# A fused conditioning, ternary-weight feed-forward kernel: four W_proj units written as bf16 and widened to fp32r by DMAs, with their products two slots later, and three squared hidden layers rounded to fp32r by DMAs

## What was changed

Units p2, p3, p4 and p5 (`WIDE`) get their `final` written over `w_raw` as bf16, and a DMA of the GpSimd queue writes them from there into `w2t` as fp32r. TensorE runs the product of such a unit two slots later than before: p2 in slot 9, p3 in slot 11 ahead of fc7, p4 in slot 14 ahead of p6, p5 in slot 15 ahead of p7. For hidden layers 3, 4 and 5 (`CAST`) ScalarE no longer writes `h_hi`; a DMA of the GpSimd queue makes it from `h`, and VectorE computes `h_lo` four slots after the layer's unit instead of two. There is one more buffer of `h`. GpSimd issues all these DMAs and the additions of fourth powers one after the other, in the order of the new loop.

```diff
-    A_BUFS, H_BUFS, H4_BUFS, HILO_BUFS, Z_BUFS = 4, 3, 3, 5, 3
+    A_BUFS, H_BUFS, H4_BUFS, HILO_BUFS, Z_BUFS = 4, 4, 3, 5, 3
+    WIDE, WIDE_LAG = [2, 3, 4, 5], 2
+    CAST = [3, 4, 5]
+    def widened(u):
+        return UNITS[u][0] == "proj" and UNITS[u][1] in WIDE
+    def products_in(slot):
+        late = slot - WIDE_LAG
+        return ([late] if late >= 0 and widened(late) else []) + ([slot] if not widened(slot) else [])
+    def lows_in(slot):
+        return [k for k in range(NP) if unit_of("fc", k) + (4 if k in CAST else 2) == slot]
...
-            for k in range(1, NP - 1):
+            def add_fourth_power(k):
                 pool.wait_ge(h4_ready, k + 1)
                 if k > 1:
                     pool.wait_ge(h4_added, 16 * (k - 1))
                 pool.dma_start(flat(h4_sum, 0), flat(h4, k), accum_op=ALU.add).then_inc(h4_added, 16)
+            def round_hidden(k):
+                pool.wait_ge(h_ready, k + 1)
+                if k >= HILO_BUFS:
+                    pool.wait_ge(out_mm, k - HILO_BUFS + 1)
+                pool.dma_start(flat(h_hi, k), flat(h, k)).then_inc(h_hi_cast[k], 16)
+            def widen(u):
+                k = UNITS[u][1]
+                pool.wait_ge(w_final, finals_by(u, 0))
+                pool.dma_start(w2t[:, k, :, :].rearrange("p j d -> p (j d)"), w_raw[:, u, :]).then_inc(w_wide[k], 16)
+            for u in range(NU):
+                for k in hidden_in(u - 1):
+                    if k in CAST:
+                        round_hidden(k)
+                    if 0 < k < NP - 1:
+                        add_fourth_power(k)
+                if widened(u):
+                    widen(u)
...
                     relu(k)
                     square(k)
-                    high(k)
+                    if k not in CAST:
+                        high(k)
                     fourth_power(k)
...
             def final(u):
...
-                if u < NU - SPLIT:
+                if widened(u):
+                    nc.vector.tensor_tensor(tiles(w_raw[:, u, :], u), digit, shared_level(u), ALU.mult).then_inc(w_final, 1)
+                elif u < NU - SPLIT:
...
             def low(k):
                 dve.wait_ge(h_ready, k + 1)
-                dve.wait_ge(h_hi_ready, k + 1)
+                if k in CAST:
+                    dve.wait_ge(h_hi_cast[k], 16)
+                else:
+                    dve.wait_ge(h_hi_ready, rounded_by_act(k))
...
-                for k in hidden_in(u - 2):
+                for k in lows_in(u):
                     low(k)
...
-                    pe.wait_ge(w_final, finals_by(u, j))
+                    if widened(u):
+                        pe.wait_ge(w_wide[k], 16)
+                    else:
+                        pe.wait_ge(w_final, finals_by(u, j))
...
-                kind, k = UNITS[u]
-                if kind == "fc":
-                    first_product(k)
-                else:
-                    if k == NP - 2:
-                        sum_squares()
-                    second_product(k)
+                for v in products_in(u):
+                    kind, k = UNITS[v]
+                    if kind == "fc":
+                        first_product(k)
+                    else:
+                        if k == NP - 2:
+                            sum_squares()
+                        second_product(k)
```

More of the change, by code:

```diff
@@ L71, in width, with rounded_by_act @@
         return FC if UNITS[u][0] == "fc" else T
+    WIDE, WIDE_LAG = [2, 3, 4, 5], 2
[7 more added lines that the diff above has]
+        return [k for k in range(NP) if unit_of("fc", k) + (4 if k in CAST else 2) == slot]
+    def rounded_by_act(k):
+        return sum(q not in CAST for q in range(k + 1))
     def finals_by(u, j):
@@ L169, in build_adaln_ffn @@
         w_final = sem("w_final")
+        w_wide = {k: sem(f"w_wide{k}") for k in WIDE}
+        h_hi_cast = {k: sem(f"h_hi_cast{k}") for k in CAST}
         z_mm = sem("z_mm")
@@ L255, in relu @@
                 if k >= Z_BUFS:
-                    act.wait_ge(h_hi_ready, k - Z_BUFS + 1)
+                    act.wait_ge(h_ready, k - Z_BUFS + 1)
+                    act.wait_ge(h_hi_ready, rounded_by_act(k - Z_BUFS))
                 nc.scalar.activation(flat(z_relu, k), flat(z_ps, k), ACT.Relu, scale=1.0 / GAIN).then_inc(relu_done, 1)
```

## The program it belongs to

```python
def ternary(w):                       # groups of 64 along a row, made from bf16 weights
    scale = clip(mean(abs(wg)), 1e-8)
    return clip(round(wg / scale), -1, 1) * scale
y = x^T @ W_cond[subject] + bias[subject]         # per batch entry
h = square(relu(y @ ternary(W_fc).T))             # 512 -> 2048
hn = h * rsqrt(mean(square(h)) + eps)
out = x + hn @ ternary(W_proj).T                  # 2048 -> 512
```

## Where the time went without the edit

| | before |
|---|---|
| time, median of 3 runs | 68.68 us (68.04 to 69.12) |
| profiled execution: its time, its span on the slowest core | 69.03 us, 67.2 us |
| PE busy, share of the span | 52.1 us, 78% |
| DVE busy | 52.9 us, 79% |
| ACT busy | 42.2 us, 63% |
| POOL busy | 15.7 us, 23% |
| DVE / ACT / PE busy in 30 to 40 us | 9.70 / 9.72 / 7.92 us |
| DVE / ACT / PE busy in 40 to 50 us | 9.86 / 9.41 / 9.16 us |
| DVE / ACT / PE busy in 50 to 60 us | 9.90 / 9.32 / 9.20 us |
| mean busy share of the 16 DMA engines in 30 to 60 us | 0.49, 0.32, 0.30 by 10 us |

### Its profile

How to read it: one execution, slowest core, us unless ns; L and a number is a source line. 1 busy time by engine, 2 the same in 40 slices (tenths; PEclk the granted TensorE clock), 3 DMA queues, 4 the chain that set the end, 5 groups by cost and what they waited for, 6 DMA issues and landing times.

```text
span 67.2 us, 874 instructions; the slowest of 8 cores (64.3 to 67.2 us)
## 1 busy us (share of the span) xinstructions
PE 52.1 (78%) x281; PEld 40.1 (60%) x281; DVE 52.9 (79%) x105; ACT 42.2 (63%) x67; POOL 15.7 (23%) x32
## 2 busy tenths in 40 slices
PE   2999401999169999793959997997997998999800
PEld 1334100999049998581848595695695974698500
DVE  4659912259999929889899999999999999993350
ACT  3400000238368199999999989979999999930000
POOL 3999993000000000050013050310130040004000
PEclk9999965557975799999999999999999999999999
DMA  0597999999999999989703508053035026000034
GB/s 0 152 160 180 149 136 155 177 196 184 157 154 160 161 171 185 195 138 207 134 5 69 87 15 141 0 93 63 5 57 99 10 41 115 0 0 0 0 133 179
DMA packets 4020, 7.16 MB, mean 107 GB/s; under 512 B 560, under 2 KB 560, under 8 KB 4016
## 3 DMA queue, kind: packets, MB, share of 16 engines
q0 software_dynamic: 3168, 5.77, 53.5%
q1 hardware_dynamic: 704, 1.08, 7.0%
q10 hardware_dynamic: 144, 0.26, 1.1%
HBM read 9.21 MB, written 0.52 MB: 145 GB/s over the span
## 4 chain that ended last, share of the span: by engine, by line
issue 22%; DMA 20%; PE 18%; ACT 17%; DVE 16%; POOL 1%; POOLq 1%; DVEq 1%; ACTq 0%
DMA w_raw<-w_units 14%; PE z_ps L464 8%; DMA h_sum<-h 5%; PE mean_ps L450 5%; DVE w_abs L309 3%; ACT z_relu L257 3%; ACT h_hi L270 3%; ACT h L264 3%; ACT w_raw L250 3%; PE acc_ps L478 3%; PE acc_ps L513 3%; DVE w1t L324 3%; DVE w_raw L318 2%; DVE y_lo L346 2%; DVE h_lo L340 2%
## 5 line engine op out<-in xcount | busy, mean ns | idle before, releaser
L464 PE MATMUL z_ps<-y_hi,w1t 128*128 128x256 f32 x64 | 18.3, 318 | 0.0
L250 ACT ACTIVATE w_raw<-w_raw 128x1024 int16<-128x1024 bf16 x16 | 16.8, 1057 | 1.9 <-DVE w_raw L318 1.9
L464 PE MATMUL z_ps<-y_lo,w1t 128*128 128x256 f32 x64 | 16.7, 295 | 0.0
L235 POOL DMA_DIRECT2D h_sum<-h x6 | 5.4, 904 | 38.4 <-ACT h L276 30.6
L246 ACT CAST level<-mean_ps 128x256 bf16<-128x256 f32 (+1 forms) x16 | 7.5, 469 | 10.4 <-PE mean_ps L450 10.4
L478 PE MATMUL acc_ps<-w2t,h_hi 128*128 128x512 f32 x32 | 13.5, 421 | 0.3 <-DVE w2t L324 0.3
L464 PEld LDWEIGHTS z_ps<-y_hi,w1t 128*128 128x128 f32 x64 | 13.1, 205 | 0.8 <-issue 0.2
L464 PEld LDWEIGHTS z_ps<-y_lo,w1t 128*128 128x128 f32 x64 | 13.0, 204 | 0.2
L478 PE MATMUL acc_ps<-w2t,h_lo 128*128 128x512 f32 x32 | 12.6, 395 | 0.0
L318 DVE TENSOR_TENSOR w_raw<-w_raw,level 128x1024 uint16<-128x1024 uint16 x16 | 11.1, 692 | 0.5
L324 DVE TENSOR_TENSOR w1t<-w_raw,level 128x1024 fp32r<-128x1024 int16 x8 | 9.8, 1221 | 0.0
(11 more groups left out here) (53 smaller groups left out, 51.0 us busy)
## 6 DMA issues: line engine op xcount, KB each, us to landing
w_raw<-w_units POOLq DMA_DIRECT2D x16, 256.0 KB, 15.7
h_sum<-h POOLq DMA_DIRECT2D x6, 256.0 KB, 3.4
x_sb<-x SPq DMA_DIRECT2D x1, 512.0 KB, 6.3
out<-x_sb SPq DMA_DIRECT2D x2, 256.0 KB, 2.1
cond_all<-cond ACTq DMA_DIRECT2D x1, 256.0 KB, 3.5
small_sb<-small SPq DMA_DIRECT2D x1, 35.0 KB, 3.3
```

Source lines behind the costliest of these rows:

```text
L235: pool.dma_start(flat(h4_sum, 0), flat(h4, k), accum_op=ALU.add).then_inc(h4_added, 16)
L250: nc.scalar.activation(w_raw[:, u, :].bitcast(I16), w_raw[:, u, :], ACT.Tanh, scale=-CODE).then_inc(digit_ready, 1)
L464: mm = nc.tensor.matmul(z_ps[:, k % 2, j, :], w1t[:, k, t, j * P:(j + 1) * P], part[:, t, :], start=(t == 0 and part is y_hi), stop=(t == ...
```

## Forecast, written ahead of the run

VectorE, ScalarE and TensorE were taken as near their limits together from 33 to 61 us. VectorE's 2.1 us saving is given back and the tail adds 1.5 us: 70.2 us, lowered to 69.9 us for ScalarE's saving; range 66.9 to 72.4 us.

## Measured

Slower: a run takes 18.8% more time than it did.

The changed kernel takes 80.88 us, median of 4 runs (80.33 to 81.14), against 68.83 us of the kernel before (68.04 to 69.12). That is 12 us more. Some executions of either kernel run longer, with a lower clock on the cores of one die, and the ratio without them is 1.188, with a 95% interval of 1.174 to 1.203 (the medians above give 1.175). The forecast was 69.9 us, with a range that ended at 72.4 us.

What follows compares the result with a forecast made beforehand.

Steps and rivals of the forecast that it cites:

- What VectorE and ScalarE save: Finals and roundings removed: four finals at 0.69 instead of 1.22 us save VectorE 2.1 us; three roundings save ScalarE 1.9 us.
- Which widening is late: Slot 11: p3 lands near 52 us, its product runs ahead of fc7's, layer 7 comes about 2 us later, returning 2.1 us.
- The tail: After p4 lands near 57 us, four W_proj products (7.5 us) and row sums (about 0.5 us) remain: 1.5 us more.
- The other side, 66.6 us: DMAs issued early land in 2 to 3 us, TensorE never waits, VectorE's 2.1 us reaches the end; over 2% faster: 0.25.

## Review

### Why the prediction was wrong

**The main cause.** The weights of unit p2, finished by VectorE at 36.2 us, were sent to be widened only at 44.3 us, because GpSimd issues in order and first had to issue two additions of fourth powers, each of which waits for the landing of the one before (one every 3.9 us). TensorE, in order too, waited 5.4 us for p2 and later 2.9 us for p4, and with each of these pauses its clock went to half for several microseconds. With nothing changed but the order in which GpSimd issues the DMAs, the kernel took 72.4 us instead of 80.9 us: this order is 8.5 of the 12 us. With p4 and p5 also back in VectorE's hands and in their old slots it took 68.9 us beside 68.8 us of the kernel before: the rest goes with the widening of p4 and p5 and their late products in the tail.

**What VectorE and ScalarE save.** The prediction took 0.69 us for a final to bf16 instead of 1.22 us. The trace has 0.68 to 0.69 us, so the price was right. VectorE's busy time fell by 1.5 us, not by the full 2.1 us that the sum said; what took the rest is not shown.

**Which widening is late.** This step failed. The prediction named two places that matter, p3 ahead of the W_fc unit fc7, and p4 in the tail. It let p3 land near 52 us from DMAs that start at about 46 us, and indeed it was sent at 48.3 us, which with a landing 4.2 us later is 52.5 us. But it never asked the same of p2, one widening earlier in the queue. The additions before the change, issued at 34.97, 38.84 and 43.07 us (two released by the landing of the one before, the third by ScalarE), had to be laid against p2's final. Its widening stands behind the third of them, which gives a send near 44 us and a landing near 48 us; TensorE was free at 43.3 us. When p3 landed, TensorE was still behind, and it reached p3 only at 55.9 us.

**The clock.** This step was missing. Every product after the waits was costed at 1.87 us, the full-clock duration. The product of p2 alone took 3.75 us, at a granted clock of 0.50. The tail of four products and the row sums was put at 8.0 us and took 11.7 us, at 0.71. With the pauses filled by dummy matmuls the clock stayed at 1.00, the same tail took 8.6 us and the kernel 77.2 us (75.9 to 80.3) instead of 80.9 us, although the weights came no earlier. From VectorE's final for p1 on, the last piece of work ahead of the changed units, the cores took 43.6 to 48.1 us, and 40.5 to 42.7 us with the pauses filled (33.4 us before). The Trainium skill, TensorE: Matmul & The Clock Gate, section "HAM oscillation — how this bites in real kernels", describes this pattern, a wait for a DMA between products that sends the array back to its lower clock; the filled run agrees, with 1.00 against 0.50.

**The tail.** The prediction said that TensorE would still have four W_proj products to do once p4 had landed. That is what happened, but p4 landed at 63.2 us and not near 57 us, since the loss before had moved everything. With only the queue's order mended, TensorE on the slowest core ran the tail at 0.63 of its clock for 8.3 us, 3.1 us lost. From VectorE's final for p1 to its last step that kernel took 67.4 - 32.5 = 34.9 us, and with p4 and p5 back in their slots, at full clock, 63.1 - 33.1 = 30.0 us. Of this difference of about 5 us some 3.1 us are clock, and the other 1.9 us are the size of the one product more that stands behind the row sums. Two cores of the mended order kept the full clock through the tail and still took 2.8 and 3.8 us longer than before, so the late products cost about as much by themselves as the clock did on the slowest core. What set off the lower clock there stays open: the slowest core had pauses of 0.9 and 1.4 us just before, but a core with pauses of 1.0 and 1.3 us at the same places kept the full clock.

**The other side, 66.6 us.** It supposed DMAs landing in 2 to 3 us and a saving that reaches the end. Widenings landed in 4.2 us. And in the kernel with only p2 and p3 widened, ahead of the additions, where TensorE no longer waited for them (and they landed in 3.1 us), the saving of VectorE still went into two of its own waits, 0.69 us for the last layer's rounding and 0.51 us for the last addition, so the time did not move (ratio 0.9996, 0.989 to 1.010). The prediction had expected a loss of this kind behind the product of p3, which now precedes that of fc7: layer 7 about 2 us later, and the saving given back. The saving was given back, but in that kernel fc7's product began only 0.5 us later than before, counted from VectorE's final for p1 (18.5 against 18.0 us). So the direction held and its size did not.

**The parts alone.** The three roundings by DMA alone took 68.2 us beside 69.0 us before, without a measurable loss. The four widenings alone took 81.2 us. The loss comes with the widenings, not with the roundings.

### What to carry to other kernels

When work moves to a queue that issues in order, list every entry of that queue with the time at which its own wait ends, and set each new entry, the first one above all, behind the latest wait in front of it; a wait for a landing in front of unrelated transfers is paid by all of them. Issue first what TensorE needs, and let sums that nobody reads until the end stand behind. When a row shows that TensorE will stand still for microseconds, cost the work after the pause at both clock levels: here 8.3 us of waiting brought some 4 to 6 us more.

### What the runs showed of the hardware that was not expected

- The lower clock can come after the pause is over. After the wait of 2.86 us ahead of p4, the first matmuls of 512 columns ran at full clock (0.39 us each) for about 1.2 us; then they took 0.63 us each for about 6.5 us, with TensorE busy throughout, before full clock came back:

```profile
63.34 0.48 PE L529 MATMUL acc_ps<-w2t,h_hi 128*128 128x512 f32 x1 [2.86 <-DMA w2t<-w_raw]
...
64.35 0.39 PE L529 MATMUL acc_ps<-w2t,h_hi 128*128 128x512 f32 x1
...
65.34 0.63 PE L529 MATMUL acc_ps<-w2t,h_lo 128*128 128x512 f32 x1
...
70.89 0.63 PE L529 MATMUL acc_ps<-w2t,h_hi 128*128 128x512 f32 x1
...
71.64 0.39 PE L529 MATMUL acc_ps<-w2t,h_hi 128*128 128x512 f32 x1
```

- Dummy matmuls on zeros were enough to keep the granted clock at 1.00 on all eight cores through a wait of 5 us.
- A DMA within the core that widens 256 KB of bf16 to 512 KB of fp32r took 4.2 us from issue to landing in the changed kernel, a rounding of 256 KB 3.7 us, an addition of 256 KB 3.5 us: twice the bytes written for 0.5 us more. It is not a fixed price: with the widenings issued ahead of the additions they took 3.6 us (four of them) and 3.1 us (two) at the median, where the additions beside them took 3.4 and 3.5 us.
